# The residual is stored without the convolution's bias, and GpSimd adds the bias while the samples are gathered

### Which function is being tuned?

```python
def _ln_c(v, eps=1e-6):                    # layer norm over channels
    m, s = jnp.mean(v, axis=1, keepdims=True), jnp.var(v, axis=1, keepdims=True)
    return (v - m) / jnp.sqrt(s + eps)

# deformable 3x3 convolution: 18 offsets for each pixel from a 3x3 convolution,
# then 9 taps for each pixel, each the weighted sum of 4 corners
offset = conv3x3(xn, offset_w) + offset_b
sampled = sum(vals(corner) * w(corner) for corner in 4)      # (B, C, 9, H, W)
conv = einsum('bckhw,ock->bohw', sampled, weight) + bias     # bias: (256,)

x = x + conv(_ln_c(x))
t = tokens(x)
# mixture of 8 experts (256 -> 256 -> 256, exact gelu), top 2 by a softmax router
t = t + moe(_ln_t(t))
out = from_tokens(t)
```

### What does the change do?

In phase A GpSimd no longer adds the bias to each group's tokens: `resid` is stored straight from `xtok`, the buffers `xres_out` and the semaphore `a_res` are gone, and ScalarE's copy into `xtok` waits for the store of two steps before in place of GpSimd's add. The bias is loaded later, after phase A's work with `b2_sb`, whose place it takes in a larger buffer. In phase B GpSimd adds the bias in place to `xres`, one 128x1024 add for each group, after gather 13 and ahead of gather 14 of the 36; `evacuate` waits for this add in place of the load.

```diff
@@ -40,6 +40,7 @@
 LOW_PE = [0, 2, 8, 9, 10]
 LOW_DVE = [m for m in range(PAIRS) if m not in LOW_PE]
 A_FIN = A_L2 + 16
+N_BIAS = SLOTS + 5
 
 
 def build(nc, x, conv_w, conv_b, off_w, off_b, router_w, w1, b1, w2, b2, const, out):
@@ -78,7 +79,7 @@
         xin = [work[:, q:q + 1, :].rearrange("p s (k n) -> p (s k) n", k=CC) for q in (0, 1)]
         def tok4(s):
             return work[:, s:s + 1, :].rearrange("p s (j c) -> p (s j) c", j=TILES)
-        xtok, xnorm, xres_out = [tok4(2), tok4(3)], [tok4(4), tok4(5)], [tok4(6), tok4(7)]
+        xtok, xnorm = [tok4(2), tok4(3)], [tok4(4), tok4(5)]
         offs_sb = work[0:OM, 8, 0:ROWS * PX].rearrange("p (r x) -> p r x", r=ROWS)
         samp = sb("samp", [P, 2, 2, C])
         sT_hi = sb("sT_hi", [P, 2, 2, CC, P], f32r)
@@ -102,7 +103,8 @@
         neg = sb("neg", [P, P], f32r)
         obias = sb("obias", [OM, 1])
         b1_sb = sb("b1_sb", [P, NE, 2])
-        b2_sb = sb("b2_sb", [3 * NE, C])
+        cbias_sb = sb("cbias_sb", [P, C])
+        cbias, b2_sb = cbias_sb[:, :], cbias_sb[0:3 * NE, :]
         small = sb("small", [P, 380])
         def sm(a, n):
             return small[:, a:a + n]
@@ -128,7 +130,7 @@
         t36 = spare[:, 576:612]
         set_out = spare[:, 612:612 + 2 * WI].rearrange("p (s n) -> p s n", s=2)
         samp_flat = samp[:, :, :, :].rearrange("p a q c -> p (a q c)")
-        cbias, zero_sb = samp_flat[:, 0:C], samp_flat[:, C:C + ENTRY]
+        zero_sb = samp_flat[:, C:C + ENTRY]
         sel = cst[0:OM, C_SEL:C_PART].rearrange("p (x o) -> p x o", x=3)
         ps = ctx.enter_context(nc.psum_tensor("ps", [P, 8, 512], f32))
         bank = lambda n: ps[:, n, :]
@@ -138,7 +140,7 @@
         s_cwhi = sem("s_cwhi"); s_cwlo = sem("s_cwlo")
         s_xin = [sem("s_xin0"), sem("s_xin1")]
         a_t1 = sem("a_t1"); a_xt = sem("a_xt"); a_ve = sem("a_ve"); a_std = sem("a_std"); a_nb = sem("a_nb"); a_xn = sem("a_xn")
-        a_res = sem("a_res"); a_t2 = sem("a_t2"); a_hi = sem("a_hi"); a_lo = sem("a_lo")
+        a_t2 = sem("a_t2"); a_hi = sem("a_hi"); a_lo = sem("a_lo")
         a_oc = sem("a_oc"); a_os = sem("a_os"); a_ot = sem("a_ot"); a_off = sem("a_off"); a_pos = sem("a_pos"); a_set = sem("a_set")
         s_tab = [sem("s_tab0"), sem("s_tab1")]; s_res = [sem("s_res0"), sem("s_res1")]; s_set = sem("s_set")
         s_stage = sem("s_stage"); s_ehi = sem("s_ehi"); s_elo = sem("s_elo")
@@ -146,7 +148,7 @@
         s_gath = [sem(f"s_gath{n}") for n in range(SLOTS)]
         s_mul = sem("s_mul"); s_acc = sem("s_acc"); s_sT = sem("s_sT"); s_shi = sem("s_shi"); s_slo = sem("s_slo")
         s_neg = sem("s_neg"); s_slp = sem("s_slp"); s_stat = sem("s_stat"); s_ident = sem("s_ident")
-        s_conv = sem("s_conv"); s_ev = sem("s_ev"); s_xr = sem("s_xr")
+        s_conv = sem("s_conv"); s_ev = sem("s_ev"); s_xr = sem("s_xr"); s_xb = sem("s_xb"); s_cb = sem("s_cb")
         s_ve = sem("s_ve"); s_std = sem("s_std"); s_nb = sem("s_nb"); s_tn = sem("s_tn"); s_tnT = sem("s_tnT")
         s_tnhi = sem("s_tnhi"); s_tnneg = sem("s_tnneg"); s_tnlo = sem("s_tnlo")
         s_rt = sem("s_rt"); s_lm = sem("s_lm"); s_ex = sem("s_ex"); s_comb = sem("s_comb")
@@ -229,7 +231,6 @@
             sp.dma_start(cst[:, :], const).then_inc(s_const, 16)
             load_x(0, 0)
             load_x(1, 1)
-            sp.dma_start(cbias, bass.AP(conv_b.tensor, 0, [[0, P], [1, C]])).then_inc(s_bias, 16)
             NC_, NO_ = KK * CC * C, KK * CC * OC
             sp.dma_start(stage_w[:, NC_:NC_ + NO_], off_w).then_inc(s_wload, 16)
             sp.dma_start(stage_w[:, NC_ + NO_:NC_ + NO_ + CC * NE], router_w).then_inc(s_wload, 16)
@@ -251,9 +252,9 @@
                     sp.wait_ge(a_t1, i + 1)
                     load_x(i + 2, q)
                 if on(i, 0):
-                    sp.wait_ge(a_res, i + 1)
+                    sp.wait_ge(a_xt, i + 1)
                     sp.dma_start(resid[ds(i, 1), :, :].rearrange("a p n -> (a p) n"),
-                                 xres_out[q].rearrange("p j c -> p (j c)")).then_inc(s_res[q], 16)
+                                 xtok[q].rearrange("p j c -> p (j c)")).then_inc(s_res[q], 16)
                 if on(i, N_LAG):
                     o = i - N_LAG
                     b, g = o // GPI, o % GPI
@@ -303,6 +304,8 @@
                     sp.wait_ge(s_elo, 1)
                     sp.dma_start(stage_e, w2).then_inc(s_stage, 16)
 
+            sp.wait_ge(s_b2, 1)
+            sp.dma_start(cbias, bass.AP(conv_b.tensor, 0, [[0, P], [1, C]])).then_inc(s_cb, 16)
             sp.wait_ge(s_set, 16 * G)
             for q in range(2):
                 sp.wait_ge(s_res[q], 16 * (G // 2))
@@ -340,22 +343,6 @@
                 for edge in (img[:, :, 0, :], img[:, :, PY - 1, :], img[:, :, 1:PY - 1, 0],
                              img[:, :, 1:PY - 1, PX - 1]):
                     pool.memset(edge.bitcast(f32), 0.0).then_inc(s_zero, 1)
-            pool.wait_ge(s_bias, 16 * 6)
-
-            def phase_a(i, q, first):
-                pool.wait_ge(a_xt, i + 1)
-                if not first:
-                    pool.wait_ge(s_res[q], 8 * (i - q))
-                pool.tensor_tensor(xres_out[q], xtok[q],
-                                   cbias.rearrange("p (a c) -> p a c", a=1).broadcast_to([P, TILES, C]),
-                                   ALU.add).then_inc(a_res, 1)
-
-            for i in range(2):
-                phase_a(i, i, True)
-            with pool.Fori(1, G // 2) as two:
-                for q in range(2):
-                    phase_a(2 * two + q, q, False)
-
 
             pool.wait_ge(s_tabz, 16 * 4 * B)
             for q in range(2):
@@ -363,8 +350,18 @@
                 pool.wait_ge(s_res[q], 16 * (G // 2))
             pool.wait_ge(a_t2, G)
 
+            def add_bias(i):
+                pool.wait_ge(s_xr, 16 * (i + 1))
+                pool.tensor_tensor(xres[:, :, :], xres[:, :, :],
+                                   cbias.rearrange("p (a c) -> p a c", a=1).broadcast_to([P, TILES, C]),
+                                   ALU.add).then_inc(s_xb, 1)
+
             def gathers(i, first):
                 for n in range(TAPS):
+                    if n == N_BIAS:
+                        if first:
+                            pool.wait_ge(s_cb, 16)
+                        add_bias(i)
                     if first and n == SLOTS - 1:
                         pool.wait_ge(a_ot, G)
                     if not first or n >= SLOTS:
@@ -396,7 +393,7 @@
                 if on(i, 0):
                     act.wait_ge(a_t1, i + 1)
                     if not isinstance(i, int) or i >= 2:
-                        act.wait_ge(a_res, i - 1)
+                        act.wait_ge(s_res[q], 8 * (i - q))
                     act.activation(xtok[q], ps[:, 0:2, :].rearrange("p b (j c) -> p (b j) c", c=C), ACT.Copy).then_inc(a_xt, 1)
                 if on(i, H_LAG):
                     o = i - H_LAG
@@ -436,7 +433,7 @@
                     act.wait_ge(s_convw, 16)
                     weights_high(i)
                 if i == O_LAG:
-                    act.wait_ge(s_bias, 16 * 6)
+                    act.wait_ge(s_bias, 16 * 5)
                 phase_a(i, i % 2)
             with act.Fori(A_PEEL // 2, G // 2) as two:
                 for q in range(2):
@@ -449,7 +446,7 @@
                 act.activation((w1h, w2h)[n].rearrange("p e k n -> p (e k n)"), stage_e, ACT.Copy).then_inc(s_ehi, 1)
 
             experts_high(0)
-            act.activation(b2_hi, b2_sb[:, :], ACT.Copy).then_inc(s_b2hi, 1)
+            act.activation(b2_hi, b2_sb, ACT.Copy).then_inc(s_b2hi, 1)
 
             def first_corner(i, m, first):
                 for q in range(2):
@@ -679,11 +676,11 @@
                     experts_low(0)
 
                     dve.wait_ge(s_b2hi, 1)
-                    dve.tensor_scalar(b2_sb[:, :], b2_sb[:, :], cst[0:3 * NE, C_PART:C_PART + 1], None,
+                    dve.tensor_scalar(b2_sb, b2_sb, cst[0:3 * NE, C_PART:C_PART + 1], None,
                                       ALU.mult).then_inc(s_b2raw, 1)
                     dve.wait_ge(s_b2raw, 1)
                     dve.scalar_tensor_tensor(b2_parts, b2_hi.bitcast(f32), cst[0:3 * NE, C_PART + 1:C_PART + 2],
-                                             b2_sb[:, :], ALU.mult, ALU.add).then_inc(s_b2, 1)
+                                             b2_sb, ALU.mult, ALU.add).then_inc(s_b2, 1)
                 phase_a(i, i % 2)
 
             def corner(i, m, c):
@@ -710,7 +707,7 @@
 
                 dve.wait_ge(s_conv, PAIRS * i + LAST_PAIR[2 * h + 1] + 1)
                 if h == 0:
-                    dve.wait_ge(s_xr, 16 * (i + 1))
+                    dve.wait_ge(s_xb, i + 1)
                     after(dve, s_init, 2 * i)
                 dve.tensor_tensor(x1[:, 2 * h:2 * h + 2, :], bank(2 + h).rearrange("p (j c) -> p j c", c=C),
                                   xres[:, 2 * h:2 * h + 2, :], ALU.add).then_inc(s_ev, 1)
```

### What does the profiler show before the change?

How to read it: one execution, slowest core, us unless ns; L and a number is a source line. 1 busy time by engine, 2 the same in 40 slices (tenths; PEclk the granted TensorE clock), 3 DMA queues, 4 the chain that set the end, 5 groups by cost and what they waited for, 6 DMA issues and landing times.

```text
span 3134.2 us, 73433 instructions
## 1 busy us (share of the span) xinstructions
PE 3004.0 (96%) x22688; PEld 2777.5 (89%) x22688; DVE 2832.6 (90%) x7881; ACT 2055.5 (66%) x3818; POOL 1456.9 (46%) x1198
## 2 busy tenths in 40 slices
PE   5886799999999999999999999999999999999998
PEld 5776699999999999999999999999999999999997
DVE  6898999999999999999999999999999999999984
ACT  5554566666766666666667666766666666676664
POOL 3232744545455554454554455444545445544430
PEclk9998999999999999999999999999999999999999
DMA  9997867777777767766767777677767777767750
GB/s 283 283 266 231 316 230 233 231 231 233 230 233 235 230 224 231 236 226 233 232 228 237 232 231 231 226 231 230 232 231 231 232 231 232 234 225 231 233 166 14
DMA packets 248292, 719.81 MB, mean 230 GB/s; under 512 B 41627, under 2 KB 75315, under 8 KB 247867
## 3 DMA queue, kind: packets, MB, share of 16 engines
q0 software_dynamic: 165888, 604.05, 58.8%
q1 hardware_dynamic: 82363, 115.24, 12.0%
HBM read 647.54 MB, written 71.65 MB: 229 GB/s over the span
## 4 chain that ended last, share of the span: by engine, by line
PE 78%; DVE 9%; issue 5%; ACT 4%; SPq 1%; DMA 1%; DVEq 1%; POOL 0%; ACTq 0%
PE ps L971 23%; PE ps L986 21%; PE ps L1002 19%; PE ps L946 9%; DVE samp L699 3%; ACT moe L496 2%; PE ps L1043 2%; PE ps L959 1%; DVE moe L737 1%; PE ps L1055 1%; DVE xres L599 1%; DMA sets<-xres 1%; DVE small L721 1%; ACT h_hi L508 1%; SPq L266 1%
## 5 line engine op out<-in xcount | busy, mean ns | idle before, releaser
L375 POOL DMA_INDIRECT work<-table,set_b x576 | 699.6, 1215 | 680.1 <-DVE samp L699 569.3
L375 POOL DMA_INDIRECT work<-table,set_a x576 | 678.0, 1177 | 705.8 <-DVE samp L699 591.0
L542 ACT ACTIVATE sT_hi<-ps 128x512 fp32r<-128x512 f32 x576 | 343.8, 597 | 808.0 <-PE ps L946 807.9
L971 PE MATMUL ps<-cw,sT_hi 128*128 128x256 f32 x4608 | 864.3, 284 | 0.2 <-ACT sT_lo L469 0.2
L971 PEld LDWEIGHTS ps<-cw,sT_hi 128*128 128x128 f32 x4608 | 745.0, 189 | 44.2 <-DVE sT_lo L705 2.2
L986 PE MATMUL ps<-tnT_hi,big 128*128 128x512 f32 x2048 | 766.8, 415 | 1.8 <-ACT moe L511 1.8
L1002 PE MATMUL ps<-big,h_hi 128*128 128x256 f32 x4096 | 744.7, 280 | 6.1 <-DVE moe L737 6.0
L699 DVE SCALAR_TENSOR_TENSOR samp<-work,set_a,samp 128x256 f32<-128x256 f32 x1728 | 721.4, 477 | 5.0 <-ACT samp L463 1.9
L699 DVE SCALAR_TENSOR_TENSOR samp<-work,set_b,samp 128x256 f32<-128x256 f32 x1728 | 717.9, 478 | 4.2 <-ACT samp L463 1.4
L971 PE MATMUL ps<-cw,sT_lo 128*128 128x256 f32 x2304 | 652.3, 283 | 0.0
L1002 PEld LDWEIGHTS ps<-big,h_hi 128*128 128x128 f32 x4096 | 638.0, 188 | 15.6 <-issue 5.4
(11 more groups left out here) (113 smaller groups left out, 3360.4 us busy)
## 6 DMA issues: line engine op xcount, KB each, us to landing
table<-work SPq DMA_DIRECT2D x128, 256.0 KB, 5.1
work<-in_x SPq DMA_DIRECT2D x32, 512.0 KB, 5.6
resid<-work SPq DMA_DIRECT2D x32, 512.0 KB, 5.7
xres<-resid SPq DMA_DIRECT2D x32, 512.0 KB, 4.4
out<-moe SPq DMA_DIRECT2D x64, 256.0 KB, 2.7
work<-table,set_a POOLq DMA_INDIRECT x576, 5.3
work<-table,set_b POOLq DMA_INDIRECT x576, 5.2
moe<-in_w SPq DMA_DIRECT2D x2, 2048.0 KB, 8.5
```

The source lines that it names most:

```text
L375: pool.indirect_dma_start(out=work[:, n % SLOTS, :], out_offset=None, in_=table_flat, in_offset=bass.IndirectOffsetOnAxis(ap=set_sb[n // H ...
L542: act.activation(sT_hi[:, m % 2, :, :, :].rearrange("p q k n -> p (q k n)"), bank(m % 2), ACT.Copy).then_inc(s_shi, 1)
L971: ins = pe.matmul(ps[:, 2 + j // 2, (j % 2) * C:(j % 2 + 1) * C], h[:, m % 2, q, k, :], cw[:, t, k, part * C:(part + 1) * C], start=t == 0 ...
```

### How fast was the old version?

| | before |
|---|---|
| measured time, median | 3135.04 us |
| span of the profiled execution (its own time is this span) | 3134.2 us |
| TensorE (PE) busy | 3004.0 us (96%) |
| VectorE (DVE) busy | 2832.6 us (90%) |
| ScalarE (ACT) busy | 2055.5 us (66%) |
| GpSimd (POOL) busy | 1456.9 us (46%) |
| bytes moved by DMA | 719.81 MB, mean 230 GB/s |
| chain that ended last | PE 78%, DVE 9%, issue 5%, ACT 4% |

### Did it help?

New time over old: 1.0167, so slower.

| | before | after |
|---|---|---|
| time, median | 3135.26 us (4 runs) | 3187.55 us (4 runs, 3185.75 to 3190.13) |
| ratio | | 1.0167, 95% interval [1.0153, 1.0182] |
| span of the profiled execution | 3134.2 us | 3188.1 us |
| first to last start of ScalarE's high copy of the samples (phase B) | 315.8 to 3049.8: 2734.0 us | 310.4 to 3103.7: 2793.3 us |

The kernel became slower by 52 us. The last row splits the difference of the spans: phase B starts 5.4 us earlier and then takes 59.3 us longer, 1.85 us for each of 32 groups.

A forecast was written before the change was run, and what follows sets the result against it. The prediction took VectorE, held by GpSimd's add, to set phase A's step, and in phase B TensorE to wait for VectorE's samples. 3135 - 10 + 26 = 3151 us, predicted as 3150 us, range 3118 to 3176 us.

The forecast's parts named there:

- both terms of the sum: Phase A's shorter steps, counted as 10 us gained, and phase B's 32 adds holding VectorE, counted as 26 us lost.
- The failed step: Phase B: each add holds VectorE 1.6 us a group, of which 0.8 us reaches TensorE, 26 us over 32 groups.
- the lead is nearly spent at this place: Phase B, group's start behind the statistics: VectorE's lead over TensorE, about 3 us idle a group, was taken as spent.
- phase A's gain: Phase A: removing GpSimd's add frees VectorE about 1.9 us in some 26 steps, at most 49 us; 10 us counted.
- other limits stand close behind: Phase A: SyncE's queue (4.56 us of each 8.22 us on table stores) and DMA engines at nine tenths limit the gain.
- The way to the other side: Corner updates not held or lead absorbs all, phase A gives 0.7 us in 26 steps: 3117 us; chance of faster 0.28.

### Why the time rose, and where the forecast failed

The forecast was 3150 us, between 3118 and 3176 us, slower; the kernel took 3187.55 us. That it would be slower, and by GpSimd's add holding VectorE in phase B, was right; both terms of the sum were mis-sized.

**The main cause.** In phase B GpSimd's 128x1024 add, which reads SBUF, holds VectorE's operations with two operands in SBUF for nearly its whole length. These are the corner updates, which add the corners of each sample. Beside an add of 2.42 us four of them took 4.03 us in place of 1.66 us. The kernel with the change but without these adds took 3130.77 us: the 32 adds cost 56.8 us, 1.77 us each. With memsets that kept GpSimd busy for 3.2 us a group and read nothing, it took 3130.41 us and no corner update was longer than 541 ns, so it is not the time on GpSimd's queue and not late gathers of samples. Timeline of the kernel before, the four updates of the same place and the transposes that wait for this pair:

```profile
900.11 1.66 DVE L699 SCALAR_TENSOR_TENSOR samp<-work,set_a,samp 128x256 f32<-128x256 f32 x4
...
901.78 0.84 DVE L699 SCALAR_TENSOR_TENSOR samp<-work,set_a,samp 128x256 f32<-128x256 f32 x2
```

```profile
903.22 0.60 PE L946 MATMUL ps<-cst,samp 128*128 128x128 f32 x4
```

The last update ended at 902.62 us and the transposes began at 903.22 us: a lead of 0.60 us. A hold of 2.37 us less 0.60 us is 1.77 us, close to what each add cost: 1.77 us by the medians, 1.85 us by the length of phase B in the two traces. These transposes of TensorE, which did not wait in the kernel before, waited 1.68 us for the samples with the add.

The Trainium skill, in "SBUF — State Buffer", section "Who interferes with whom", says that a VectorE instruction with two SBUF inputs contends with a GpSimd instruction that reads SBUF and not with one that only writes it. The traces agree on both sides: the four updates took 2.37 us longer beside the add, and none was longer than 541 ns beside the memsets.

**The failed step: how much of an add VectorE would be held, and how much of that would reach TensorE.** The forecast took 1.6 us held, because it supposed that part of the add would fall beside operations on PSUM, and let half of that through, 0.8 us, 26 us in all. Held were 2.3 us (74.2 us more busy time of these updates over 32 adds) and 1.77 us came through, 56.8 us in all. The place was misjudged: the add starts 0.13 us after the first of the four corner updates, and they go on until it has ended, with nothing of PSUM beside it. Nor did a share of one half have a source: what comes through is the hold less the lead. That the lead is nearly spent at this place, just behind the group's statistics, was right: with an add of half the length (1.30 us) the loss was 24.7 us, so the other 1.11 us of add cost 1.00 us of time.

**Mis-sized too: phase A's gain.** The forecast counted 10 us; the run without the adds shows 4.6 us (3135.4 to 3130.8). That other limits stand close behind was right; that they would leave 0.4 us of each of 26 steps was not, as the mean step went from 8.21 us to 8.15 us. The chain that ended last, which ran mostly over VectorE in phase A before, now runs along SyncE's queue, which issues the DMAs: its rows are 88% of the chain in 100 to 240 us of the run without the adds, and the DMA engines are busy for 92% of that time. VectorE's freed 1.9 us turned into a wait of 1.86 us for the store of the sets. The bytes count: with half of the residual's bytes and the same number of stores in phase A the kernel took 3109.51 us, 21 us less. One issue fewer for SyncE gained nothing: with the residual's store moved from SyncE's queue to ScalarE's the kernel took 3140.29 us, 9.5 us more. Why it took more, rather than the same, stays open. The Trainium skill, in "DMA: Bandwidth & Descriptors", section "Issuing engines are not separate DMA queues", says that DMAs started by ScalarE, SyncE or GpSimd run on the same 16 DMA engines; the run with ScalarE's queue agrees, in that it gained nothing.

**The way to the other side** was that the updates are not held, or the lead absorbs it, with 3117 us. Both were tested by the runs: the updates are held, and the lead at this place, 0.60 us, was too short. With the same adds ten gathers later the kernel took 3133.31 us, ratio to before 0.9993 [0.9983, 1.0003], although the hold is nearly as long there (2.2 us): it covers time in which VectorE would have waited for ScalarE, 1.7 us a group.

### What carries over to other kernels?

Where a GpSimd operation that reads SBUF runs beside VectorE operations on two operands in SBUF (or, as in phase A here, a cast or a TENSOR_SCALAR of 128x72), cost it to VectorE at its full length, less the lead that VectorE has over the bounding engine at that very place. Read the lead from the two rows, the producer's end and the consumer's start, and look for a place where VectorE waits anyway; here the same add cost 57 us at one gather and about 2.5 us ten gathers later. When a hold is taken out of a stage whose DMA engines are nearly full (92% here), ask which wait comes next before counting the gain: here it came back as a wait for a store.

### What did the runs show of the hardware that was not expected?

- GpSimd took 2.41 us for a 128x1024 add of fp32, 1.30 us for 128x512, and 0.96 us for a 128x1024 memset. Beside the memsets VectorE's corner updates kept their length, but a 128x4 TENSOR_SCALAR took 0.89 us in place of 0.16 us and ended with the memset; the operations behind it were late by 0.07 us only.
- Issuing one of phase A's stores from ScalarE's queue in place of SyncE's made the kernel 9.5 us slower; the stores left on SyncE's queue took longer to land (4.8 us in place of 4.2 us for the sets), the load of the input less (4.9 us in place of 5.3 us).
